# A round of the row maximum ahead of the second scores in periods 2, 3, 5 and 7 of every pair of heads

**Profile.** One profiled execution on the slowest core, in us unless ns is written; L12 is line 12 of the kernel. 1 busy time (PEld: TensorE's weight loads), 2 busy tenths in 40 slices (PEclk: granted clock), 3 DMA queues, 4 the chain that ended last, 5 costly groups with the idle time before them and its releaser, 6 DMA issues.

```text
span 2090.2 us, 48135 instructions
## 1 busy us (share of the span) xinstructions
PE 1996.9 (96%) x19790; PEld 1510.3 (72%) x19790; DVE 1552.7 (74%) x1998; ACT 1249.6 (60%) x1639; POOL 1474.3 (71%) x742
## 2 busy tenths in 40 slices
PE   6999999999999999999999999999999988779798
PEld 5777777777777777777777777777777744337577
DVE  6677777877777778777777787777777757888756
ACT  5666667766666676767676767676767673122322
POOL 3777777777777777777777777777777745646435
PEclk9999999999999999999999999999999999889899
DMA  6301121311111113111111131111000010305344
GB/s 180 82 12 39 29 59 33 92 29 45 29 44 29 44 45 92 32 42 32 42 32 40 32 102 39 32 42 30 19 23 10 16 71 1 122 8 164 121 138 145
DMA packets 67351, 115.80 MB, mean 55 GB/s; under 512 B 9504, under 2 KB 49952, under 8 KB 64704
## 3 DMA queue, kind: packets, MB, share of 16 engines
q1 hardware_dynamic: 67136, 112.73, 18.6%
HBM read 95.07 MB, written 17.63 MB: 54 GB/s over the span
## 4 chain that ended last, share of the span: by engine, by line
PE 78%; DVE 13%; issue 5%; POOL 2%; ACT 1%; DMA 0%; SPq 0%; POOLq 0%; DVEq 0%; ACTq 0%
PE ps L519 19%; PE ps L511 16%; PE ps L485 12%; PE ps L474 11%; PE ps L503 7%; PE ps L688 5%; DVE amx L1345 4%; DVE Otn L1367 2%; PE ps L465 1%; DVE V L1330 1%; PE ps L534 1%; POOL qm L1824 1%; PE ps L671 1%; PE ps L569 1%; DVE KL L1326 1%
## 5 line engine op out<-in xcount | busy, mean ns | idle before, releaser
L1887 POOL TENSOR_TENSOR acc<-acc,PR 128x1024 f32<-128x1024 f32 x472 | 1128.0, 2390 | 315.3 <-ACT PR L1203 278.4
L1345 DVE TENSOR_REDUCE amx<-ps 128x2 f32<-128x1024 f32 x512 | 623.3, 1218 | 191.4 <-PE ps L503 185.9
L1203 ACT ACTIVATE PR<-ps 128x1024 f32<-128x1024 f32 x512 | 518.7, 1019 | 201.1 <-PE ps L511 200.7
L519 PE MATMUL ps<-PR,V 128*64 128x256 f32 x4096 | 500.4, 386 | 0.4 <-ACT PR L1203 0.3
L519 PEld LDWEIGHTS ps<-PR,V 128*64 128x64 f32 x4096 | 271.7, 137 | 166.6 <-issue 29.4
L1059 ACT ACTIVATE ps<-NM 128x1024 f32<-128x1024 f32 x231 | 236.6, 1026 | 192.2 <-DVE V L1330 172.1
L485 PE MATMUL ps<-wv,C 64*128 64x256 f32 x4608 | 316.0, 281 | 1.1
L485 PEld LDWEIGHTS ps<-wv,C 64*128 64x128 f32 x4608 | 305.7, 187 | 11.9 <-issue 4.3
L511 PE MATMUL ps<-qh,KH 64*128 64x256 f32 x2048 | 311.2, 297 | 3.2 <-ACT ps L1059 2.9
L474 PE MATMUL ps<-C,wk 64*128 64x512 f32 x2304 | 305.7, 392 | 2.6 <-DVE wk L1619 1.6
L511 PE MATMUL ps<-ql,KH 64*128 64x256 f32 x2048 | 293.7, 280 | 0.0
(11 more groups left out here) (183 smaller groups left out, 1972.2 us busy)
## 6 DMA issues: line engine op xcount, KB each, us to landing
we<-we_split SPq DMA_DIRECT2D x12, 1536.0 KB, 7.2
wk<-wk_split SPq DMA_DIRECT2D x60, 192.0 KB, 3.3
wv<-wv_split SPq DMA_DIRECT2D x30, 384.0 KB, 4.8
bc<-wm_rows SPq DMA_DIRECT2D x32, 256.0 KB, 4.4
craw<-in_ctx SPq DMA_DIRECT2D x28, 256.0 KB, 4.0
piece<-in_we SPq DMA_DIRECT2D x48, 128.0 KB, 2.1
we_split<-piece_hi SPq DMA_DIRECT2D x48, 128.0 KB, 1.7
we_split<-piece SPq DMA_DIRECT2D x48, 128.0 KB, 1.8
```

What stands on the lines that cost most here:

```text
L519: mm = pe.matmul(psO[half(h), :], V[:, c * KT + 2 * hf + k, hd * DH:hd * DH + DH], PR[:, slot, h, k, :], start=(first and hf == 0 and k == ...
L1203: act.activation(PR[:, pr_slot(t, hf), :, :, :].rearrange("p h k n -> p (h k n)"), ps[:, bank:bank + 2, :].rearrange("p h n -> p (h n)"), ...
L1345: dve.tensor_reduce(amx[:, :, t, c], first_max(n) if pair == 0 else psG, AX.X, ALU.max).then_inc(g_max, 1)
L1887: pool.tensor_tensor(flat(acc[:, :, :, :]), flat(acc[:, :, :, :]), flat(PR[:, pr_slot(t, hf), :, :, :]), ALU.add).then_inc(acc_done, 1)
```

**Starting point.**

- median of three runs: 2092.24 us
- the profiled execution's own time: 2092.04 us
- its span: 2090.2 us
- TensorE matmuls (PE) busy: 1996.9 us, 96%
- VectorE (DVE) busy: 1552.7 us, 74%
- GpSimd (POOL) busy: 1474.3 us, 71%
- ScalarE (ACT) busy: 1249.6 us, 60%
- reductions of rounds, L1345: 512 of 1218 ns
- first scores, L503 (two a round): 1024 of 434 ns

**Reference program.**

```python
q = (x @ Wq).reshape(b, n, h, d).transpose(0, 2, 1, 3)
k = (context @ Wk).reshape(b, -1, h, d).transpose(0, 2, 1, 3)
v = (context @ Wv).reshape(b, -1, h, d).transpose(0, 2, 1, 3)
sim = jnp.einsum('bhid,bhjd->bhij', q, k) * scale      # 256 rows x 4096 keys a head
attn = jax.nn.softmax(sim, axis=-1)
out = jnp.einsum('bhij,bhjd->bhid', attn, v)
...
return out @ Wo + bo
```

**Change tried.** In periods 2, 3, 5 and 7, where place 0 of `ROUNDS` is empty, the round of place 1 (rounds 3, 5, 10 and 15) is now made ahead of the second half of the scores and not behind it. In these periods the round in the middle of the projection (place 2) comes after 4 of 9 parts of a key projection and not 7, or after 8 of 18 parts of a value projection and not 14. The order on the other engines is as it was.

```diff
@@ -856,13 +856,12 @@
                         if p > 1:
                             project_out(pi, psX)
                         scores_of(t, 0)
-                    if rounds[0] is not None:
-                        next_guess(rounds[0])
+                    lead = rounds[1] if rounds[0] is None else rounds[0]
+                    if lead is not None:
+                        next_guess(lead)
                     scores_of(t, 1)
                     if final:
                         early(t, 0)
-                    if rounds[1] is not None:
-                        next_guess(rounds[1])
                     if has_job(t, final):
                         job = JOBS[t]
...
                         project(job, low_bank(t), psB,
-                                (lambda: next_guess(rounds[2])) if rounds[2] is not None else (lambda: None), rounds[0] is not None)
+                                (lambda: next_guess(rounds[2])) if rounds[2] is not None else (lambda: None), lead is not None)
                     elif rounds[2] is not None:
                         next_guess(rounds[2])
```

**Outcome.** Change in run time: +1.1%.

| | before | after |
|---|---|---|
| median | 2092.12 us (4 runs) | 2114.22 us (4 runs) |
| range | 2090.25 to 2093.61 | 2113.16 to 2114.97 |
| span of the profiled execution | 2090.2 us | 2112.9 us |

The ratio is 1.0108, 95% interval 1.0092 to 1.0124: the change makes the kernel 22.1 us slower.

A forecast was written before the change was run, and what follows sets the result against it. The prediction took TensorE, busy 96% of the span, as the bound. Waits of 0.3 + 0.65 + 0.2 = 1.15 us a pair over 31 pairs gave 36 us, less 2 us: 2126 us, range 2112 to 2137.

The forecast's parts named there:

- The direction, and the wait for the round before as its cause: Moved rounds lose the 0.82 us of second scores that covered the previous round's reduction; slower by over 0.2%, chance 0.92.
- Period 5 at 0.65 us a pair: Going into period 5, the division makes the reduction later, so TensorE waits 0.6 us in one pair, 0.7 in the next.
- Period 2 at 0.3 us a pair: Going into period 2, TensorE stands still about 0.35 to 0.4 us for round 2's reduction; taken as 0.3 on average.
- Period 7 at 0.2 us a pair: Period 7 also follows a round in place 3; estimated 0.2 us, as half follow a value projection whose drain starts sooner.
- Period 3 waits for nothing: Period 3 follows no round in place 3, so its moved round should wait for nothing.
- Two us back from earlier middle rounds: 2 us taken off: sooner middle rounds let VectorE reach drains sooner, and in a few periods rounds fill seed waits.
- that a round would fill a wait of the second scores for their seed: In a few periods the moved round fills time the second scores spent waiting for their seed; part of the 2 us.
- The strongest way to the other side, reductions moving forward by 0.6 us: Earlier middle rounds free VectorE, late reductions come 0.6 us sooner, new waits vanish: about 2085 us; chance of faster 0.03.

**Why the prediction was right, and where its terms were off.**

The cause of the 22 us is a wait that the old order covered. A pair of heads takes eight periods, and during them TensorE makes 16 rounds of first scores for the next pair, all in one pair of banks, so a round may start only when VectorE has reduced the one before. The old order put 0.82 us of other scores between the sum of the weighted values and the next round; the new one puts that round straight behind the sum. TensorE gets there 1.87 us after the sum began, and in three of the four moved places the reduction isn't done by then: it ends mostly at 1.99 us in period 2, at 2.45 in period 5, and at 1.99 in period 7 of every other pair. TensorE, busy 96% of the span, stands still with the other scores queued behind the round: these three periods grew by 28.7 us in all, period 5 alone by 18.9. Its order alone costs nothing that shows: with the same order and only the three late reductions cut from 1.22 to 0.41 us, by leaving three quarters of their scores out, the kernel took 2089.18 us against 2091.61 for the kernel before on the same chip, and the same cut in the old order changed nothing (2090.54 us).

The Trainium skill (PSUM — Partial Sum Buffer, section "Engine vs sequencer instructions") states that matmuls start and complete in program order, while a weight load may overlap matmuls in flight. The trace agrees: in one period 5 ScalarE's seed for the second scores ends at 726.97 us, and they start only at 728.84, behind the waiting round at 728.50.

Point by point:

- *The direction, and the wait for the round before as its cause.* Right. The forecast was 2126 us with a range of 2112 to 2137, and the kernel took 2114.22, near the lower end.
- *Period 5 at 0.65 us a pair.* Close: 0.60 and 0.62 us, which is 18.9 us of the 24.8 that all periods together lost. With VectorE's division moved behind the reduction in the changed kernel, it took 2101.2 us: period 5 of first pairs lost nothing any more, and that of second pairs 0.29 us.
- *Period 2 at 0.3 us a pair.* Mis-sized: 0.22 and 0.18 us. The row it was read from gives a wait of 0.35 to 0.4 us, but it lies in a pair in which the context of the next batch is brought in, one of three among the 16 first pairs. There the period is 6.52 us after the change; in most other first pairs it is 6.29 to 6.30 us, for a wait of 0.18. The average was set at 0.3 from one place of one pair, without a row of an ordinary pair.
- *Period 7 at 0.2 us a pair.* Mis-sized: 0.22 us in first pairs, 0.02 in second pairs, where the drain of a value projection comes first. The average is 0.12.
- *Period 3 waits for nothing.* Right but for hundredths: 0.01 us on average, and 0.03 in the first pairs in which no new context is brought in. With the new order in period 3 alone the kernel took 2090.95 us.
- *Two us back from earlier middle rounds.* Right in kind and too small. Periods 4 and 6 gave back 4.3 us, most of it in period 4 of second pairs: an earlier drain, an earlier inversion, and an earlier reduction in front of a round that had been waiting already before the change. With the middle rounds put back and the leading ones left, the kernel took 2122.07 us, 7.9 more than the changed kernel; its periods together were 3.6 us longer, and for the other 4.2 us no cause is shown. The other half of this term, that a round would fill a wait of the second scores for their seed, was small: all waits of scores for ScalarE's seeds were 2.9 us before and 1.8 after, and in the four periods of the change such waits stood only in period 3 of the pairs in which a new context is brought in.
- *The strongest way to the other side, reductions moving forward by 0.6 us.* It did not happen. They moved by at most 0.1 us where a leading round waits for them.

The sum as it came: 28.7 us of waits where 36 were forecast, less 4.3 us where 2 were forecast, and small differences elsewhere, are 24.8 us in the periods; 22.1 us between the medians. The spans of the two profiled executions differ by 22.7 us, since stretches that the change doesn't touch were 2.1 us shorter in the one after; the one ahead of the attention's first sum, 1.8 us shorter there, varies by up to 4 us between the traces.

**What to carry to other kernels.**

A producer that reuses one buffer may move up only as far as its consumer's last read ends. Before moving it, take the consumer's end and the producer's new start from the trace at every place it moves to, not at one: here one move was free, two cost 0.2 us and less, and one cost 0.6. Where the consumer also has other work in front of its read, putting that work behind it is worth trying first: with VectorE's division put behind the reduction, 13 of the 22 us came back, and 9 stayed.

**What the runs showed of the hardware.**

In the kernels before and after, VectorE's division (two operands in SBUF, 128 by 256) took 0.41 or 0.42 us in second pairs, the last one apart (1.12), and 0.88 to 0.95 in first pairs. The longer ones end with an instruction of GpSimd. In the kernel before, first pair:

```profile
716.11 2.39 POOL L1887 TENSOR_TENSOR acc<-acc,PR 128x1024 f32<-128x1024 f32 x1
...
717.83 0.95 DVE L1373 TENSOR_TENSOR Otn<-Ou,Otn 128x256 f32<-128x256 f32 x1
...
718.71 1.21 DVE L1345 TENSOR_REDUCE amx<-ps 128x2 f32<-128x1024 f32 x1
```

GpSimd's addition ends at 718.50 and the division at 718.78, 0.28 us later. In the kernel after, the addition ends at 727.03 (724.64 + 2.39) and the division at 727.31, again 0.28 us later. With the division behind the reduction it met the end of a shorter GpSimd instruction (724.72 + 0.73 = 725.45), took 0.45 us and ended 0.29 us behind it. The Trainium skill (SBUF — State Buffer, section "SBUF: two separate sides") states that a VectorE instruction with two inputs in SBUF and a GpSimd instruction that reads SBUF need the same pair of ports, which the one that starts first holds to its end. The three ends agree with that; no run took GpSimd's instruction away. By these rows I estimate that about 0.5 us of what stood ahead of the late reduction in period 5 of first pairs was waiting and not division.

A round starts 0.05 to 0.06 us after the reduction it waits for ends (728.44 to 728.50, 708.50 to 708.55), so such a wait can be read from the rows to within a few hundredths of a us.

Period 3 of the three first pairs in which the context of the next batch is brought in is 6.5 to 10.0 us long in the seven traced kernels, also where the edit doesn't touch it, and 6.5 in nearly all the other first pairs. Kernel before, the second of the three:

```profile
810.74 1.48 ACT L1047 ACTIVATE C<-craw 128x1536 fp32r<-128x1536 f32 x1 [2.46 <-DMA craw<-in_ctx]
812.13 1.01 ACT L1059 ACTIVATE ps<-NM 128x1024 f32<-128x1024 f32 x1
...
813.29 0.39 PE L511 MATMUL ps<-qh,KH 64*128 64x256 f32 x2 [1.13 <-ACT ps L1059]
```

There ScalarE copies a piece of the new context, and waits 2.46 us for its transfer, ahead of the seed that the second scores need; they start 0.15 us after the seed ends. How late the transfer lands differs: in the changed kernel with the short reductions the same wait is 3.07 us in the first of the three, and that period 3 is 9.98 us. Differences of 2 or 3 us between single profiles can come from there.
